# A third score bank, shared first-layer products in the shared banks, and routed tables built ahead of the routed stage

### What does this kernel compute?

```python
h = tokens(x)                                  # (64, 221, 128)
h = h + attention(layernorm(h))                # 8 heads of 64
h = h + ffn(layernorm(h))

def sparsemax(z):
    z_sorted = flip(sort(z))
    cssv = cumsum(z_sorted)
    k = sum(1.0 + r * z_sorted > cssv)         # r = 1 .. n
    tau = (cssv[k - 1] - 1.0) / k
    return maximum(z - tau, 0.0)

def ffn(t):
    shared = sum over 2 experts of gelu(t @ sw1 + sb1) @ sw2 + sb2
    probs = softmax(t @ gate_w.T + gate_b)
    top_v, top_i = top_k(probs, 2)
    routed = sum over chosen experts of top_v * (gelu(t @ rw1[e] + rb1[e]) @ rw2[e] + rb2[e])
    return shared + routed
```

### What does the change do?

Scores of unit u move from slot 2u to slot 2u-2 (units 0 and 1 to slots 0 and 1) while the thresholds stay in slot 2u; the score banks become three, taken in turn for units 0 to 11, and two for units 12 to 15. The third one is the bank that the shared experts' first layer had; its eight products now take turns in the two shared banks with the projections and the small products, and four of them, and one key projection, move to other slots. On ScalarE the GELU comes after the copy of the transposed weights within a slot. The tables are built on VectorE at the end of the second stage instead of at the start of the third. Of the zero fills, five are issued when the second stage begins, eight at its end, and eight among the block loads 4 to 11 of the third stage.

In the diff, "..." stands for lines left out; the body of `tables` is the same in both places but for the order of its first lines.

```diff
--- before.py
+++ after.py
@@ -69,6 +69,10 @@
 
 
 def scores_at(s):
+    return s if s < 2 else unit_at(s, -2)
+
+
+def threshold_at(s):
     return unit_at(s, 0)
 
 
@@ -82,6 +86,14 @@
 
 def values_at(s):
     return unit_at(s, 5) if s != 1 else UNITS - 1
+
+
+Z_BANK = tuple(u % 3 if u < 12 else u % 2 for u in range(UNITS))
+
+
+def z_before(u):
+
+    return next(v for v in range(u - 1, u - 1 - UNITS, -1) if Z_BANK[v % UNITS] == Z_BANK[u])
 
 
 OUT_AT, OVER_AT = 2, 31
@@ -105,14 +117,16 @@
 SLACK = 6
 
 
-SHARED = {2: [("q", 1, "h")], 3: [("mean2", 0, "f")], 4: [("k", 1, "h")], 5: [("var2", 0, "f")],
-          6: [("v", (0, 0, 1), "h")], 7: [("spread2", 0, "f")], 8: [("v", (0, 1, 1), "h")], 9: [("logits", 0, "f")],
-          10: [("q", 2, "h")], 11: [("xrow", 0, "f")], 12: [("k", 2, "h")], 13: [("mean", 0, "n")],
-          15: [("prefix", 0, "f"), ("v", (1, 0, 1), "h")], 16: [("q", 3, "h")], 17: [("var", 0, "n"), ("v", (1, 1, 1), "h")],
-          18: [("k", 3, "h")], 19: [("spread", 0, "n")],
-          22: [("v", (0, 0, 0), "n")], 24: [("v", (0, 1, 0), "n")], 26: [("q", 0, "n")],
-          28: [("k", 0, "n")], 29: [("v", (1, 0, 0), "n")], 31: [("v", (1, 1, 0), "n")], 33: [("base", 0, "f")]}
-UP_AT = {9: 0, 11: 1, 14: 2, 16: 3, 19: 4, 21: 5, 24: 6, 26: 7}
+SHARED = {2: [("q", 1, "h")], 3: [("mean2", 0, "f"), ("k", 1, "h")], 5: [("var2", 0, "f")],
+          6: [("v", (0, 0, 1), "h")], 7: [("spread2", 0, "f")], 8: [("v", (0, 1, 1), "h")],
+          9: [("up", 0, "f"), ("logits", 0, "f")], 10: [("q", 2, "h")], 11: [("xrow", 0, "f")],
+          12: [("k", 2, "h"), ("up", 1, "f")], 13: [("mean", 0, "n")], 14: [("up", 2, "f")],
+          15: [("prefix", 0, "f"), ("v", (1, 0, 1), "h")], 16: [("q", 3, "h"), ("up", 3, "f")],
+          17: [("var", 0, "n"), ("v", (1, 1, 1), "h")], 18: [("k", 3, "h"), ("up", 4, "f")], 19: [("spread", 0, "n")],
+          22: [("v", (0, 0, 0), "n"), ("up", 5, "f")], 24: [("v", (0, 1, 0), "n"), ("up", 6, "f")],
+          26: [("q", 0, "n"), ("up", 7, "f")], 28: [("k", 0, "n")], 29: [("v", (1, 0, 0), "n")],
+          31: [("v", (1, 1, 0), "n")], 33: [("base", 0, "f")]}
+UP_AT = {s: arg for s, v in SHARED.items() for what, arg, _ in v if what == "up"}
 EXP_AT, SOFTMAX_AT, TOP2_AT, IDS_AT = 10, 11, 13, 12
 COMBINE_AT = 31
 
@@ -464,6 +478,17 @@
                         step(i * 2 + 3, 1)
 
 
+        counts, nblk, cum = sbuf("counts", [1, NBIN]), sbuf("nblk", [1, NBIN]), sbuf("cum", [1, NBIN])
+        past = sbuf("past", [1, NBIN, AHEAD])
+        plus = sbuf("plus", [1, NBIN])
+        reached = sbuf("reached", [1, TOP, HALFB, NEXP])
+        before_f = sbuf("before_f", [1, TOP, HALFB])
+        table_f, table_i = sbuf("table_f", [1, 2, TOP, HALFB]), sbuf("table_i", [1, 2 * NBLK], I32)
+        tails = sbuf("tails", [1, NBIN], I32)
+        tails_made, tabled = sem("tails_made"), sem("tabled")
+        spare_zeroed = sem("spare_zeroed")
+        zeroed = [sem("zeroed0"), sem("zeroed1")]
+
         with ExitStack() as second:
             def sb(name, shape, dt=F32):
                 return sbuf(name, shape, dt, second)
@@ -502,11 +527,10 @@
             slot_i = sb("slot_i", [IC, 4 * TOP], I32)
             nsum, ncnt, nrec = (sb(n, [IC, 2]) for n in ("nsum", "ncnt", "nrec"))
 
-            z = banks[0:2]
+            z = (banks[0], banks[1], banks[6])
             at = banks[2]
             y = banks[3]
             shb = banks[4:6]
-            up = banks[6]
             dn = banks[7]
 
             ready = sem("ready")
@@ -535,8 +559,6 @@
             at_full_done = sem("at_full_done")
             y_done = sem("y_done")
             h2_done = sem("h2_done")
-            up_done = sem("up_done")
-            gelu_done = sem("gelu_done")
             dn_done = sem("dn_done")
             comb_done = sem("comb_done")
             lg_done = sem("lg_done")
@@ -615,9 +637,6 @@
             def packed(e, lo):
 
                 return wpack[e % 2][:, lo * FF:(lo + 1) * FF]
-
-            def up_at(s):
-                return UP_AT.get(s)
 
             def dn_at(s):
                 return UP_AT.get(s - DN_AFTER)
@@ -699,6 +718,13 @@
                         cols = slice(c * IC, (c + 1) * IC)
                         last = three(sh[0:IC, c * NEXP:(c + 1) * NEXP], x2_hi[:, cols], x2_lo[:, cols],
                                      gate_hi[:], gate_lo[:])
+                elif what == "up":
+                    if arg == 0:
+                        pe.wait_ge(x2_done, body.at(1, f=1))
+                        if body.i is None and body.nf == 0:
+                            pe.wait_ge(w_lo_done, NSH)
+                    cols = slice(arg * P, (arg + 1) * P)
+                    last = three(sh[:, 0:NT], ew_hi[:, cols], ew_lo[:, cols], x2_hi[:], x2_lo[:])
                 elif what in ("xrow", "base"):
                     if what == "base":
                         pe.wait_ge(comb_done, body.at(1, f=1))
@@ -743,7 +769,7 @@
             def pe_scores(pe, body, u, count):
 
                 p, b, j = head_of(u)
-                wait(pe, relu_done, count(u - 1, UNITS))
+                wait(pe, relu_done, count(z_before(u) + 1, UNITS))
 
 
                 if p >= 1:
@@ -753,19 +779,9 @@
                         wait_read(pe, body, kq)
                 for c in range(2):
                     q0 = b * TP + c * IC
-                    last = nc.tensor.matmul(z[u % 2][0:NI[c], c * TP:(c + 1) * TP], q_only[j][p][:, q0:q0 + NI[c]],
+                    last = nc.tensor.matmul(z[Z_BANK[u]][0:NI[c], c * TP:(c + 1) * TP], q_only[j][p][:, q0:q0 + NI[c]],
                                             k_full[p][:, b * TP:(b + 1) * TP], start=True, stop=True)
                 last.then_inc(z_done, 1)
-
-            def pe_up(pe, body, d):
-
-                cols = slice(d * P, (d + 1) * P)
-                if d == 0:
-                    pe.wait_ge(x2_done, body.at(1, f=1))
-                    if body.i is None and body.nf == 0:
-                        pe.wait_ge(w_lo_done, NSH)
-                wait(pe, gelu_done, body.at(d, f=SBLOCKS))
-                three(up[:, 0:NT], ew_hi[:, cols], ew_lo[:, cols], x2_hi[:], x2_lo[:]).then_inc(up_done, 1)
 
             def pe_dn(pe, body, d):
 
@@ -773,7 +789,7 @@
                     wait(pe, comb_done, body.at(0, f=1))
                     if body.i is None and body.nf == 0:
                         pe.wait_ge(dn_loaded, 16 * NSH)
-                pe.wait_ge(gelu_done, body.at(d + 1, f=SBLOCKS))
+                wait_read(pe, body, use_of(body, "up", d))
                 last = nc.tensor.matmul(dn[:, 0:NT], ew_dn[:, d * P:(d + 1) * P], g_raw[d % 2][:],
                                         start=d == 0, stop=d == SBLOCKS - 1)
                 if d == SBLOCKS - 1:
@@ -811,8 +827,6 @@
                         pe_scores(pe, body, scores_at(s), this_group(body))
                     if unit_part(body, transposes_at(s)):
                         pe_transposes(pe, body, transposes_at(s))
-                    if body.f and up_at(s) is not None:
-                        pe_up(pe, body, up_at(s))
                     if body.f and dn_at(s) is not None:
                         pe_dn(pe, body, dn_at(s))
                     for k, _, what, arg in uses(body, s):
@@ -837,6 +851,10 @@
                     act.wait_ge(sh_done, sh_at(body, k + 1))
                     nc.scalar.activation(v_full[:, b, c, half * HALF:(half + 1) * HALF], sh[0:IC, :],
                                          ACT.Copy).then_inc(free, 1)
+                elif what == "up":
+                    act.wait_ge(sh_done, sh_at(body, k + 1))
+                    nc.scalar.activation(g_raw[arg % 2][:], sh[:, 0:NT], ACT.Gelu,
+                                         bias=up_bias[:, arg:arg + 1]).then_inc(free, 1)
                 elif what == "xrow":
                     wait(act, scattered, body.at(0, f=1) * 128)
                     act.wait_ge(sh_done, sh_at(body, k + 1))
@@ -852,7 +870,7 @@
 
                 act.wait_ge(ntau_done, count(u + 1, UNITS))
                 for c in range(2):
-                    last = nc.scalar.activation(a[u % 2][0:NI[c], c, 0:T], z[u % 2][0:NI[c], c * TP:c * TP + T],
+                    last = nc.scalar.activation(a[u % 2][0:NI[c], c, 0:T], z[Z_BANK[u]][0:NI[c], c * TP:c * TP + T],
                                                 ACT.Relu, bias=ntau[0:NI[c], u, c:c + 1])
                 last.then_inc(relu_done, 1)
 
@@ -862,11 +880,6 @@
                         act_weights(act, s // 3)
                     if body.h and attention_at(s) is not None:
                         act_attention(act, attention_at(s), this_group(body))
-                    d = up_at(s)
-                    if body.f and d is not None:
-                        act.wait_ge(up_done, body.at(d + 1, f=SBLOCKS))
-                        nc.scalar.activation(g_raw[d % 2][:], up[:, 0:NT], ACT.Gelu,
-                                             bias=up_bias[:, d:d + 1]).then_inc(gelu_done, 1)
```

(105 more changed lines are left out.)

39 lines of the change are left out of this document (removed).

### What does the profiler show before the change?

The page is one execution under the profiler, slowest core; times in us unless marked ns, Lnnn a source line. Parts: engine busy times, 40 slices in busy tenths (PEclk is TensorE's granted clock), DMA queues, the critical chain, the costliest instruction groups (busy, mean ns, idle before and its releaser), DMA issues. The chain is left out here.

```text
span 3239.5 us, 54775 instructions
## 1 busy us (share of the span) xinstructions
PE 2877.7 (89%) x14948; PEld 2367.9 (73%) x14948; DVE 1994.2 (62%) x7433; ACT 1621.9 (50%) x3238; POOL 879.3 (27%) x770
## 2 busy tenths in 40 slices
PE   7999688999999889999998898999898974999997
PEld 5888577777777777777777777777777753777775
DVE  3321677777777777777777777777777752322332
ACT  2210455555555555555555555555555542555554
POOL 0000111111221111112211111122111132887887
PEclk9999899999999999999999999999999986999999
DMA  5321400000000000000000000000000005889997
GB/s 168 127 103 63 141 20 25 16 15 16 17 20 16 16 23 16 15 16 18 20 16 19 20 15 15 16 19 18 16 21 18 13 19 170 211 210 213 214 210 150
DMA packets 145338, 200.25 MB, mean 62 GB/s; under 512 B 45808, under 2 KB 120944, under 8 KB 145136
## 3 DMA queue, kind: packets, MB, share of 16 engines
q1 hardware_dynamic: 80960, 164.06, 16.6%
q0 software_dynamic: 62592, 34.19, 7.2%
q10 hardware_dynamic: 1584, 0.15, 0.0%
HBM read 140.27 MB, written 59.94 MB: 62 GB/s over the span
## 5 line engine op out<-in xcount | busy, mean ns | idle before, releaser
L855 ACT ACTIVATE a<-bank,ntau 111x221 f32<-111x221 f32 (+1 forms) x1024 | 400.0, 443 | 621.2 <-DVE ntau L1019 613.5
L1003 DVE MAX8 cand<-bank 111x8 f32<-111x221 f32 (+1 forms) x1024 | 352.8, 386 | 369.8 <-PE bank L756 350.4
L802 PE MATMUL bank<-at_full,v_full 111*128 111x222 f32 (+1 forms) x2048 | 515.6, 375 | 70.4 <-ACT at_full L876 69.9
L756 PE MATMUL bank<-k_full,q_only 128*111 128x222 f32 (+1 forms) x2048 | 501.1, 369 | 2.7 <-ACT a L855 2.7
L802 PEld LDWEIGHTS bank<-at_full,v_full 111*128 111x128 f32 (+1 forms) x2048 | 366.7, 195 | 177.6 <-ACT at_full L876 160.7
L1496 POOL DMA_INDIRECT out_T<-yrow,ids x264 | 407.0, 1542 | 156.1 <-issue 83.8
L756 PEld LDWEIGHTS bank<-k_full,q_only 128*111 128x111 f32 (+1 forms) x2048 | 375.7, 184 | 41.2 <-issue 11.8
L1006 DVE MATCH_REPLACE8 z_rest<-cand,bank 111x221 f32<-111x221 f32 (+1 forms) x1024 | 379.8, 379 | 0.0
L876 ACT ACTIVATE at_full<-bank 111x442 f32<-111x442 f32 x512 | 275.4, 538 | 204.5 <-PE bank L788 203.4
L1101 POOL DMA_INDIRECT bins<-xrow,slot_i x256 | 353.1, 1379 | 86.9 <-issue 74.9
L1010 DVE MAX8 cand<-z_rest 111x8 f32<-111x221 f32 (+1 forms) x1024 | 349.0, 383 | 37.6
(11 more groups left out here) (199 smaller groups left out, 5184.5 us busy)
## 6 DMA issues: line engine op xcount, KB each, us to landing
wb<-wblk SPq DMA_DIRECT2D x88, 768.0 KB
raw<-in_xT SPq DMA_DIRECT2D x32, 792.0 KB, 5.5
xr<-bins SPq DMA_DIRECT2D x88, 216.0 KB, 2.7
h_scratch<-stage SPq DMA_DIRECT2D x8, 888.0 KB, 4.9
h_next<-h_scratch SPq DMA_DIRECT2D x32, 222.0 KB, 6.7
h_res<-h_scratch SPq DMA_DIRECT2D x32, 222.0 KB, 2.5
out_T<-brow SPq DMA_DIRECT2D x32, 222.0 KB
wblk<-wpack SPq DMA_DIRECT2D x9, 512.0 KB, 2.9
```

The costliest lines, as they stand in the source:

```text
L756: last = nc.tensor.matmul(z[u % 2][0:NI[c], c * TP:(c + 1) * TP], q_only[j][p][:, q0:q0 + NI[c]], k_full[p][:, b * TP:(b + 1) * TP], start ...
L802: last = nc.tensor.matmul(y[:, b * TP:(b + 1) * TP], v_full[0:n, b, jc, cols], at_full[u % 2][0:n, jc, :], start=u == 0 and jc == 0, stop= ...
L855: last = nc.scalar.activation(a[u % 2][0:NI[c], c, 0:T], z[u % 2][0:NI[c], c * TP:c * TP + T], ACT.Relu, bias=ntau[0:NI[c], u, c:c + 1])
L1003: nc.vector.max(cd[0:NI[c], c, 0:8], zu[0:NI[c], c * TP:c * TP + T])
```

### How fast was the old version?

| what | value |
|---|---|
| time, median of 3 runs | 3231.39 us (3230.75 to 3234.77) |
| the profiled execution, its own time | 3241.22 us |
| the profiled execution, its span | 3239.5 us |
| TensorE (PE) busy | 2877.7 us, 89% |
| VectorE (DVE) busy | 1994.2 us, 62% |
| ScalarE (ACT) busy | 1621.9 us, 50% |
| GpSimd (POOL) busy | 879.3 us, 27% |
| mean granted TensorE clock | 0.957 of full speed |

### What happened to the run time?

New time over old: 0.9728, so faster.

| | before | after |
|---|---|---|
| time, median of 4 runs each | 3231.07 us | 3144.57 us (3136.22 to 3148.7) |
| ratio to before | | 0.9728 (0.9706 to 0.975) |
| span of the profiled execution | 3239.5 us | 3143.7 us |
| TensorE busy | 2877.7 us, 89% | 2877.5 us, 92% |
| mean granted TensorE clock | 0.957 | 0.963 |

The kernel became 2.7% faster: 86.5 us by the medians, 95.8 us by the two profiled executions. Against the kernel before, TensorE did the same work in the same busy time; what went is idle time.

A forecast was written before the change was run, and what follows sets the result against it. TensorE was taken to set the attention stage's pace, its idle time mostly waits for VectorE or ScalarE. Gains of 102 us there and 24 us between the stages made 126 us, giving 3,105 us, range 3,045 to 3,180.

The forecast's parts named there:

- both places: Attention stage, 3.3 us x 31 groups, about 102 us; and TensorE's idle time between the stages, 24 us.
- the sum of 126 us: Total gain forecast for the kernel: about 102 us in the attention stage's groups plus 24 us between the stages.
- The wait for the sum of the shared experts' output: Attention stage, TensorE's wait before the output rows: should go entirely, 1.4 us a group.
- the gap between the stages: TensorE idle 44.3 us between the stages: early tables and moved zero fills were to save 24 us.
- the shorter slow stretch: After the group boundary, TensorE at 0.50 of its clock: less idle time before it should save 0.9 us a group.
- the wait for the squares: Near the group boundary, still behind two thresholds: only the 0.9 us filled by the additional score product was taken.
- the 0.9 us of the prediction: Gain a group estimated from a shorter stretch at the low clock after the group boundary.
- The transposed weights: Attention stage, TensorE's wait for them, 1.8 us a group: 0.6 us of it was taken as gain.
- The new bank waits: Shared banks in the attention stage: the shared turns should return about 0.5 us a group as loss.
- 3.3 were forecast: Gain a group in the attention stage: net 2.4 us of waits plus 0.9 us from the slow stretch.
- The way to the other side: Slower, chance 0.08: eight first-layer products in shared banks each cost TensorE 0.69 us, 171 us in all, about 3,276 us.

### Why was the prediction right, and where its sum was off?

The prediction was 3,105 us (3,045 to 3,180) and faster with 0.88; the kernel took 3144.57 us against 3231.07, a ratio of 0.9728 (0.9706 to 0.975). The direction and both places were right; the sum of 126 us was 40 us too large.

**The main cause is the scores one unit ahead, on a third bank.** With everything else of the change kept and only the scores put back beside their threshold, a group took 70.41 us, as before the change (70.36 us), where the changed kernel takes 68.22 us; the whole kernel took 0.995 of the time before. With the scores ahead on two banks it took 1.0283: TensorE then waited 6.6 us a group for a ReLU to free a bank, against 1.05 us with the third bank. What the pair removes is waiting: VectorE has its input when it comes to a threshold (its idle time for the scores' product fell from 350.4 to 140.3 us over the kernel), so what lies behind that threshold on VectorE and ScalarE is ready when TensorE comes for it. The wait for the sum of the shared experts' output fell from 39.4 us over 28 groups to nothing, that for the copies of the transposed weights from 50.0 to 18.4 us. The Trainium skill, "PSUM — Partial Sum Buffer", section "Summary: rules for kernel authors", says to let an engine read PSUM in a different bank from the one a matmul writes, and to guard with a semaphore per bank; the score banks of all these kernels are used so, and no run here tests the rule; what waiting for a free bank cost with one bank too few was those 6.6 us a group.

**The second cause, a quarter of the gain, is the work taken out of the gap between the stages.** The step was that tables beside the last scatters, and 13 of 21 fills of blocks with zeros elsewhere, would save 24 us. TensorE's idle time there fell from 44.34 to 22.11 us, and with that part alone put back the kernel took 0.9792 of the time before, 21 us more than the changed kernel. Of the 22 us left, 8.5 us are eight fills whose addresses are read from a table, one in 1.06 us on average.

**The step that failed is the shorter slow stretch, and with it the wait for the squares.** The prediction took 0.9 us a group from the wait for the squares, as TensorE would fill it with a score product, and another 0.9 us from a clock that falls less. The wait for the squares rose from 53.5 to 58.0 us over the stage. On VectorE the squares stand behind the second threshold of the group, that behind the residual sum, and that behind the first threshold, which waits for its scores (3.27 us before, 3.83 after). These first scores stay where they were, at the group's start: the change moves the later ones a unit ahead, not these. So the chain takes 8.5 us before and 9.0 after, in one group of each trace. TensorE's extra product was there, but the same group's start had lost other idle time: in these groups the weight load for the last unit's values waited 0.85 us before and 0.24 after, and the mean's product waited 1.27 us for the residual sum before and 0.51 after. So TensorE came to the squares as early as before, and waited 1.96 us before and 2.07 after.

As that 2 us of idle time stayed, the clock fell behind it as before: before the change it was at 0.50 and then 0.93 in two stretches of 3 us, after it at 0.56 and 0.87, behind a stretch in which TensorE was busy for 0.93 of 3 us. The two levels are 1.2 and 2.4 GHz. The clock did fall less at another place: behind the wait for the sum, which went, it was below full in 16 of 30 groups before and in none after; with the scores alone put back, the wait and the falls (22 of 29 groups) were back, and TensorE's busy time was 64.71 us a group instead of 63.64. But the fall behind the squares became longer (mean clock of those 13 us 0.883 before, 0.830 after; why, no run shows), and in sum nothing was gained: TensorE's busy time over the whole kernel is 2877.5 us against 2877.7. The Trainium skill, "TensorE: Matmul & The Clock Gate", section "What's actually happening", says that the throttled clock is the default and that activity releases it; this trace agrees, with 0.56 right behind the idle time, though TensorE was then busy throughout, and 1.00 again from 1475 to 1481 us, when it had worked on.

**That the wait holds the clock down was tried; that removing it would pay in full fell.** With the mean and the squares handled ahead of the group's second threshold, no wait for the squares was left, the mean clock rose from 0.963 to 0.979 and TensorE's busy time fell by 1.1 us a group. So the 0.9 us of the prediction was the right size for a gain that the change as a whole did not show. But that threshold was now later, later scores waited for its ReLU, and idle time rose by 0.6 us a group; in ten of 29 groups the clock still fell, in one that was looked at behind this new wait. The kernel took 0.9681 of the time before against 0.9728.

**Terms that were off but made up for each other.** The transposed weights gave 1.1 us a group instead of 0.6. The mean of the first layer norm no longer waits for a copy out of its bank (21.1 us over the stage, 0.74 us a group, not in the sum), as another product now has the turn before it. The new bank waits, taken as 0.5 us in the shared banks, are 1.05 us, and in the score banks: 29.8 us in 56 waits, at the two units a group that still alternate between two banks. Net 2.14 us a group, where 3.3 were forecast. That the time lies in the range is in part luck: by an estimate from these waits, without the 0.5 us more from the transposed weights and the 0.74 us of the mean, 1.24 x 31 = 38 us, it would have been about 3,183 us.

**The way to the other side did not come.** It had each of the eight first-layer products wait 0.69 us for a GELU. No wait of one for a GELU is among TensorE's waits after, from 560 to 2,500 us. The price was also read too high: the 0.69 us was the wait of a weight load, and the product behind it started without idle time.

### What carries over to other kernels?

When one engine sets the pace and waits for a chain over others, start that chain earlier and give the buffer that this needs: one without the other gave nothing here, or lost 2.8%. Before pricing such a gain, follow each wait back to what starts its chain; a chain that begins inside the same short stretch is not shortened by work that is ready earlier. And count on a higher clock only where the idle time ahead of the slow stretch really goes, then look which wait comes next.

### What was not expected of the hardware?

The idle time that the change removed, 2 us a group in pieces of up to 1.5 us, gave TensorE's busy time nothing back against the kernel before (2877.7 and 2877.5 us): the clock's falls behind the wait for the sum went (16 of 30 groups, then none of 29), and those behind the wait for the squares became longer. Handling the squares earlier, which removed one wait of 2 us and added others, raised the second stage's mean clock from 0.97 to 0.99 and took 1.1 us off the busy time of a group; one fall of the clock cost TensorE about 1.5 us of busy time there (63.5 us in a group with one, 62.0 us in a group without).

Writes whose address is read from a table just before the issue came 1.12 us apart (sixteen in 17.16 us) and 1.16 us apart (eight in 8.46 us), although the issue itself takes 0.33 us; between two of them the program only reads the next address. Issues of writes to fixed places take longer themselves, 0.44 us for the same blocks and 0.65 us for blocks of the output, but follow at once: two in 0.93 us, three in 2.04 us.
